# A five-layer graph network on one core: the histogram's rows of two edge columns interleaved, the last chunk's factors kept, chunk 0's own products moved, and a shorter batch-norm chain

## The chip, the cores and the metric

The kernel runs on one core of one Trainium2 chip. The metric is the device time of one execution in microseconds (us). A measurement of this kernel can tell differences above about 0.2% from no change.

## The reference

`x` has 3125 nodes by 256 features, and there are 53125 edges (`src`, `dst`, sorted by `dst`) with four attributes each. What is computed:

```python
h = relu(layernorm(x))
deg = segment_sum(ones, dst); norm = rsqrt(deg)[src] * rsqrt(deg)[dst]
for l in range(5):
    edge_fea = concat([edge_attr[:, 3:] @ ew1[l], edge_attr[:, 0:3] @ ew2[l]])
    agg = segment_sum(norm * (h[src] + edge_fea), dst)
    h = relu(concat([h, agg]) @ mlp_w[l] + mlp_b[l])
    h = (h - mean(h)) * rsqrt(var(h) + 1e-5) * bn_g[l] + bn_b[l]   # over the nodes
    if l != 4: h = relu(h)
out = x + h
```

## The kernel before

The program has three blocks, each on all engines, with the order of every engine's work and every semaphore written out by hand.

**Block 1: degrees and edge codes.** The edges lie as 128 rows of 420. The degrees come from a histogram: each destination is split into a low digit (0 to 63) and a high digit (0 to 48). `hist(t0, b)` on VectorE (L400 to L404) makes, for 42 edge columns, the one-hots `oh_lo` (64 values) and `oh_hi` (49 values) with two comparisons of 2688 and 2058 elements a partition. TensorE then does one product of 64 by 49 for each edge column (L574) and adds all of them up in `banks[0]`. There are 10 such sets of 42 columns and two buffers, so set k waits for the products of set k-2. The one-hots lie as `p (b v t)`: the 42 edge columns are innermost, so a weight load or a moving operand of one column reads values that lie 42 elements (84 bytes) apart:

```python
oh_lo = early(EP, 2 * HCH * LO).rearrange("p (b v t) -> p b v t", b=2, v=LO)          # L140
last = nc.tensor.matmul(banks[0][0:LO, 0:HI], oh_lo[:, b, :, t], oh_hi[:, b, :, t], ...)  # L574
```

After the sets, VectorE makes the edge codes (L413, L414), checks the order of the edges, makes constants, and compares the first two turns of `lane_bc` with the lanes (`match`, L441, six times); only then does it read the histogram (L448), from which degrees, factors (`dst_factor_dram`, `dcol`) and the start of each node follow (L450 to L475). SyncE meanwhile spreads `src_lane_dram` over all partitions (L346, seven pieces, 13.4 MB) and loads the edge attributes (L347). 420 columns of lookups follow (TensorE L598; VectorE L441, L479, L489, L494), which need all of these.

**Block 2: the count matrix.** One-hots of edges in windows of five nodes (VectorE L737, which lie in pairs of tiles: `p (b n v s)` with `s=2` innermost), their products (TensorE L800) and the copies to `countsT` (ScalarE L866).

**Block 3: layer norm, five layers, output.** Features are kept transposed in `hT`, nodes in seven chunks: six of 512 columns and the last (`LAST`) of 64, in f16 as a high and a low part. A layer goes like this:

- VectorE applies the previous batch norm (`affine`, L1059) piece by piece; ScalarE makes the high part of the ReLU (`high_features`, L1196, signal `s_hhi`), VectorE the low part (`low_features`, L1069, signal `s_norm`).
- TensorE makes the messages of each block of 128 nodes (`message`, L1275: 6 products of 256 columns, from both parts, so that it waits for `s_norm`). ScalarE and VectorE write them to `hs` (L1206, L1045, signal `s_parts`).
- For chunk 0, the sums over the edges (L1293, 4 products of 512 columns for each of 25 blocks) are laid between the messages. Then come `own(0)` and `own(LAST)` (L1318: the products of the chunk's own features, 12 each), and for each further chunk its sums (L1306) and its own products.
- VectorE multiplies the sums by `dst_factor` (`combine`, L1099), adds the own products (L1104); ScalarE applies bias and ReLU (L1216); VectorE takes the statistics (L1109). `dst_factor` is one tile, which SyncE loads again for each chunk after the one before was used (`factors_in`, L950 to L953, a DMA of 32 KB for the last chunk).
- After the last chunk: `bn_aggr` of both halves (L1139), eps added (L1141), square root on ScalarE (L1231), reciprocal and a Newton step (L993 to L1000), then scale and shift (L1146, L1147). Each operation waits for the one before it by `s_chain`.

After the last layer the batch norm is applied, TensorE transposes back, VectorE adds `x` (L1166), which SyncE loads again as soon as the last sums are done (L971), and SyncE stores the output (L979).

## Time and profile before

| what | value |
|---|---|
| median of 3 runs | 1174.79 us (1174.31 to 1176.73) |
| the profiled execution, its own time | 1178.15 us |
| its span, first to last instruction | 1176.4 us |
| mean granted TensorE clock | 0.961 of full speed |
| busy: TensorE / its weight loads | 1043.6 us (89%) / 604.2 us (51%) |
| busy: VectorE / ScalarE / GpSimd | 495.4 us (42%) / 271.6 us (23%) / 112.4 us (10%) |

Times of a stage are read in us from the span's start. Block 1 runs to about 147 us, block 2 to about 263 us, the five layers from about 285 to 1157 us. "PE" is the matmul part of TensorE, "PEld" its weight loads, DVE is VectorE, ACT is ScalarE, POOL is GpSimd, SPq is SyncE's queue, which issues DMAs. A row of the timeline may merge several instructions of one kind (x4); the bracket at its end tells how long the engine stood idle before them and whose work ended that. The ends of matmuls are modelled, so a single one looks longer (about 0.2 us) than the distance between two in a stream.

### The profile page before, as it was taken

The numbers are of one execution on the slowest core, as the hardware profiler recorded it, in microseconds if no ns is written. First come the engines' busy times: TensorE is split into PE (matmuls) and PEld (weight loads), VectorE is DVE, ScalarE is ACT, GpSimd is POOL, SyncE is SP. The second block draws the span as 40 slices with busy tenths as digits, with TensorE's granted clock in tenths as the row PEclk, the third lists the DMA queues.
The fourth block names the chain that finished last, engine by engine and source line by source line (L and its number), as shares of the span: only waits on it lengthen the run. The fifth ranks groups of instructions, "written<-read, shape, count | busy, mean of one in ns | idle before, by whom it ended". The sixth has DMA issues, their size and how long they took to land.

```text
span 1176.4 us, 17922 instructions
## 1 busy us (share of the span) xinstructions
PE 1043.6 (89%) x6780; PEld 604.2 (51%) x6780; DVE 495.4 (42%) x843; ACT 271.6 (23%) x569; POOL 112.4 (10%) x85
## 2 busy tenths in 40 slices
PE   4978865557999997999997999997999997999995
PEld 4977854444644444644444644444644444644444
DVE  6577897976321125521125521125521216511115
ACT  4400077876200013300013300013300003300002
POOL 4005067670000000000000000000000000000000
PEclk9999987997999998999998999998999998999997
DMA  7815020001000000000000000000000000000006
GB/s 273 358 24 43 21 30 9 10 1 45 1 9 18 9 9 11 18 15 11 9 9 10 18 16 10 9 9 10 18 18 9 9 9 10 0 18 9 9 9 219
DMA packets 38331, 39.81 MB, mean 34 GB/s; under 512 B 19541, under 2 KB 32753, under 8 KB 37408
## 3 DMA queue, kind: packets, MB, share of 16 engines
q1 hardware_dynamic: 37584, 37.18, 10.1%
q0 software_dynamic: 720, 2.29, 1.2%
q8 instruction: 14, 0.23, 0.1%
q14 instruction: 13, 0.11, 0.0%
HBM read 34.63 MB, written 4.84 MB: 34 GB/s over the span
## 4 chain that ended last, share of the span: by engine, by line
PE 70%; DVE 3%; DMA 1%; ACT 1%; issue 1%; DVEq 0%
PE bank L1306 46%; PE bank L1293 9%; PE bank L1275 8%; PE bank L1318 7%; DMA work<-dst_factor_dram 1%; DVE countsT L1166 1%; DVE work L1099 0%; DVE work L1059 0%; PE bank L1256 0%; ACT hs L1180 0%; ACT hT L1187 0%; DVE hT L1158 0%; DVE stats L1109 0%; DVE small L1139 0%; ACT hT L1216 0%
## 5 line engine op out<-in xcount | busy, mean ns | idle before, releaser
L1306 PE MATMUL bank<-countsT,hs 128*128 (+1 forms) x3000 | 559.1, 348 | 0.0
L1306 PEld LDWEIGHTS bank<-countsT,hs 128*128 128x128 f16 x3000 | 259.5, 98 | 295.0
L1099 DVE TENSOR_TENSOR work<-bank,work 128x512 f32<-128x512 f32 (+1 forms) x70 | 43.6, 623 | 466.9 <-PE bank L1306 448.7
L1216 ACT ACTIVATE hT<-work,small 128x512 f32 (+2 forms) x70 | 46.8, 668 | 610.3 <-DVE work L1104 610.3
L1275 PE MATMUL bank<-work,hT 128*128 128x256 f16 (+1 forms) x750 | 108.0, 286 | 29.0 <-DVE hT L1069 29.0
L1293 PE MATMUL bank<-countsT,hs 128*128 128x512 f16 x500 | 127.4, 380 | 0.0
L1275 PEld LDWEIGHTS bank<-work,hT 128*128 128x128 f16 (+1 forms) x750 | 75.6, 102 | 68.5 <-DVE hT L1069 32.5
L800 PE MATMUL bank<-hT 128*128 128x125 f16 x625 | 51.7, 243 | 45.2 <-DVE hT L737 31.1
L1045 DVE SCALAR_TENSOR_TENSOR hs<-bank,dcol,hs 128x256 f16<-128x256 f32 (+1 forms) x125 | 59.9, 482 | 69.2 <-ACT hs L1206 67.6
L1318 PE MATMUL bank<-hT,work 128*128 (+2 forms) x420 | 84.3, 352 | 0.0
L866 ACT CAST countsT<-bank 128x500 f16<-128x500 f32 (+1 forms) x157 | 78.6, 597 | 20.1 <-PE bank L800 19.9
L1206 ACT ACTIVATE hs<-bank,dcol 128x256 f16<-128x256 f32 (+1 forms) x125 | 59.0, 473 | 103.9 <-PE bank L1275 102.3
L800 PEld LDWEIGHTS bank<-hT 128*128 128x128 f16 x625 | 43.9, 109 | 57.5 <-DVE hT L737 48.7
L1104 DVE SCALAR_TENSOR_TENSOR work<-bank,work 128x512 f32<-128x512 f32 (+1 forms) x70 | 43.7, 625 | 57.3 <-PE bank L1318 55.9
L598 PE MATMUL bank<-hT,countsT 128*128 128x25 f16 x840 | 58.7, 220 | 10.2 <-issue 5.9
L1293 PEld LDWEIGHTS bank<-countsT,hs 128*128 128x128 f16 x500 | 48.5, 98 | 35.9 <-issue 1.0
L598 PEld LDWEIGHTS bank<-hT,countsT 128*128 (+1 forms) x840 | 56.6, 162 | 12.2 <-issue 8.0
L1318 PEld LDWEIGHTS bank<-hT,work 128*128 128x128 f16 x420 | 37.7, 98 | 43.7
L574 PE MATMUL bank<-countsT 128*64 128x49 f16 x420 | 51.0, 308 | 9.7 <-DVE countsT L402 9.7
L574 PEld LDWEIGHTS bank<-countsT 128*64 128x64 f16 x420 | 50.9, 218 | 9.9 <-DVE countsT L402 9.9
L737 DVE TENSOR_TENSOR hT<-lane_pairs,work 128x2048 f16<-128x2048 f16 (+1 forms) x40 | 49.9, 1248 | 7.9 <-PE bank L800 6.4
L737 DVE TENSOR_TENSOR hT<-key_pairs,work 128x2000 f16<-128x2000 f16 (+1 forms) x40 | 51.3, 1283 | 0.0
(166 smaller groups left out, 576.8 us busy)
## 6 DMA issues: line engine op xcount, KB each, us to landing
countsT<-src_lane_dram SPq DMA_DIRECT2D x7, 1920.0 KB, 19.8
work<-dst_factor_dram SPq DMA_DIRECT2D x30, 256.0 KB, 3.2
hs<-in_x SPq DMA_DIRECT2D x1, 3072.0 KB
work<-in_L_gnn_mlp_w SPq DMA_DIRECT2D x5, 512.0 KB, 3.9
countsT<-in_x SPq DMA_DIRECT2D x4, 640.0 KB, 6.6
out<-countsT SPq DMA_DIRECT2D x4, 640.0 KB
edge_weight<-hT SPq DMA_DIRECT2D x7, 120.0 KB, 1.7
hT<-in_edge_attr SPq DMA_DIRECT2D x1, 826.9 KB
```

What stands on the lines that cost most here:

```text
L574: last = nc.tensor.matmul(banks[0][0:LO, 0:HI], oh_lo[:, b, :, t], oh_hi[:, b, :, t], start=False, stop=False)
L598: last = nc.tensor.matmul(look_banks[j][:, t * BLOCKS:(t + 1) * BLOCKS], edges, factors[:, s, :], start=(s == 0), stop=(s == 1))
L737: last = nc.vector.tensor_tensor(made[:, b % 2, 0:pairs], all_of[:, :].rearrange("p (v s) -> p v s", s=2).unsqueeze(1).broadcast_to([P, pa ...
L800: last = nc.tensor.matmul(banks[q % 4][:, m * KEYS:(m + 1) * KEYS], pair_src[:, b % 2, j // 2, :, j % 2], pair_key[:, b % 2, j // 2, :, j ...
L866: nc.scalar.copy(counts3[:, :, q * QUAD * WIN:(q * QUAD + windows) * WIN], banks[q % 4][:, 0:windows * KEYS].rearrange("p (d a) -> p a d", ...
L1045: nc.vector.scalar_tensor_tensor(hs4[0:n, i, 1], banks[4 + i % MB][0:n, 0:D], dcol[0:n, i:i + 1], hs4[0:n, i, 0], ALU.mult, ALU.subtract). ...
L1206: nc.scalar.activation(hs4[0:n, i, 0], banks[4 + i % MB][0:n, 0:D], ACT.Copy, scale=dcol[0:n, i:i + 1]).then_inc(s_hi, 1)
L1216: nc.scalar.activation(hT3[:, h, bass.ds(c * CH, width(c))], summed[:, h, 0:width(c)], ACT.Relu, bias=bias_now[:, h:h + 1]).then_inc(s_rel ...
L1275: last = nc.tensor.matmul(banks[4 + i % MB][0:n, 0:D], part(f, s, i // CB, (i % CB) * P, n), weights[:, ws, 2 + f, :], start=(f == 0 and s ...
L1293: last = nc.tensor.matmul(banks[h][:, 0:CH], hs4[:, i, s, h * P:(h + 1) * P], countsT[:, i * NP:i * NP + CH], start=(i == 0 and s == 0), s ...
L1306: last = nc.tensor.matmul(banks[h][:, 0:w], hs4[:, i, s, h * P:(h + 1) * P], countsT[:, bass.ds(c * CH + i * NP, w)], start=(i == 0 and s ...
L1318: last = nc.tensor.matmul(to, weights[:, ws, f, h * P:(h + 1) * P], part(f, s, c, 0, w), start=(f == 0 and s + ws == 0), stop=(f == HALVES ...
```

## The change

Four edits, independent of each other:

1. **Histogram.** The one-hots lie as `p (b m v s)`, with two edge columns (`s=2`) innermost: a product now reads values that lie 2 elements (4 bytes) apart. The comparisons have the same number of elements; the digits are compared from a table of 128 elements instead of 2688.
2. **Factors of the last chunk.** They are loaded once, into `tail_factor`, before the first layer. `factors_in(.., LAST)` goes, and with it the wait of the last chunk's `combine` for that DMA.
3. **Messages and own products.** A message's four products from the high parts wait for `s_hhi` alone, and its two from the low parts for `s_norm`. `own(0)` moves from behind chunk 0's sums to between the first three messages and these sums. The copy of the bias on VectorE comes behind `affine(l, 2)`.
4. **Batch norm.** The first half is aggregated before the second half's last statistics. ScalarE takes the root from the variance itself, with eps as its bias, beside VectorE's addition of eps and negation of the mean. The Newton step's last product is folded into its end (`bn_gain`), and the shift is one operation a half.

```diff
-        oh_lo = early(EP, 2 * HCH * LO).rearrange("p (b v t) -> p b v t", b=2, v=LO)
-        oh_hi = early(EP + 2 * HCH * LO, 2 * HCH * HI).rearrange("p (b v t) -> p b v t", b=2, v=HI)
+        oh_lo = early(EP, 2 * HCH * LO).rearrange("p (b m v s) -> p b m v s", b=2, v=LO, s=2)
+        oh_hi = early(EP + 2 * HCH * LO, 2 * HCH * HI).rearrange("p (b m v s) -> p b m v s", b=2, v=HI, s=2)
...
-                        last = nc.vector.tensor_tensor(oh[:, b], digit_of[:, 0:size], digit[:, bass.ds(t0, HCH)]
-                                                       .unsqueeze(1).broadcast_to([P, size, HCH]), ALU.is_equal)
+                        own = digit[:, bass.ds(t0, HCH)].rearrange("p (m s) -> p m s", s=2)
+                        last = nc.vector.tensor_tensor(
+                            oh[:, b], digit_of[:, 0:size].unsqueeze(1).broadcast_to([P, HCH // 2, size, 2]),
+                            own.unsqueeze(2).broadcast_to([P, HCH // 2, size, 2]), ALU.is_equal)
...
-                            last = nc.tensor.matmul(banks[0][0:LO, 0:HI], oh_lo[:, b, :, t], oh_hi[:, b, :, t],
+                            last = nc.tensor.matmul(banks[0][0:LO, 0:HI], oh_lo[:, b, t // 2, :, t % 2], oh_hi[:, b, t // 2, :, t % 2],
...
                 weights_in(0)
+                sp.dma_start(tail_factor[:, :], dst_factor_dram[LAST * CH:LAST * CH + TAIL_CH].partition_broadcast(P)).then_inc(s_tf, 16)
+                sp.wait_ge(s_tf, 16)
...
                     with sp.Fori(1, LAST) as c:
                         factors_in(l * NCH + c, c)
-                    factors_in(l * NCH + LAST, LAST)
...
-                        if h == 0:
-                            dve.wait_ge(s_df, 16 * n + 16)
-                        nc.vector.tensor_tensor(summed[:, h, 0:w], banks[h][:, 0:w], dst_factor[:, 0:w],
+                        if w < CH:
+                            factor = tail_factor[:, 0:w]
+                            dve.wait_ge(s_tf, 16)
+                        else:
+                            factor = dst_factor[:, 0:w]
+                            if h == 0:
+                                dve.wait_ge(s_df, (l * LAST + c) * 16 + 16)
+                        nc.vector.tensor_tensor(summed[:, h, 0:w], banks[h][:, 0:w], factor,
...
-                    chunk_stats(n0 + LAST, LAST, 0, TAIL)
+                    chain(chunk_stats(n0 + LAST, LAST, 0, TAIL))
+                    nc.vector.memset(bn_shift, 0.0)
+                    nc.vector.bn_aggr(bn_mv[:, 0], stats4[:, 0].rearrange("p c s -> p (c s)"))
                     chain(chunk_stats(n0 + LAST, LAST, 1, TAIL))
-                    nc.vector.memset(bn_shift, 0.0)
-                    for f in range(HALVES):
-                        last = nc.vector.bn_aggr(bn_mv[:, f], stats4[:, f].rearrange("p c s -> p (c s)"))
-                    chain(last)
-                    nc.vector.tensor_scalar(bn_v, bn_mv[:, :, 1], EPS, None, ALU.add).then_inc(s_bnvar, 1)
+                    nc.vector.memset(bn_less, 0.0)
+                    nc.vector.bn_aggr(bn_mv[:, 1], stats4[:, 1].rearrange("p c s -> p (c s)")).then_inc(s_bnvar, 1)
                     dve.wait_ge(s_bnvar, l + 1)
+                    nc.vector.tensor_scalar(bn_v, bn_mv[:, :, 1], EPS, None, ALU.add)
+                    chain(nc.vector.tensor_scalar(bn_less, bn_mv[:, :, 0], -1.0, None, ALU.mult))
                     dve.wait_ge(s_bnroot, l + 1)
...
-                    newton(bn_v, bn_r, bn_t, aff[:, 1, cols], bn_scale, chain)
-                    chain(nc.vector.scalar_tensor_tensor(bn_t, bn_mv[:, :, 0], -1.0, bn_scale, ALU.mult, ALU.mult))
-                    chain(nc.vector.tensor_tensor(bn_shift, bn_t, aff[:, 2, cols], ALU.add))
+                    chain(nc.vector.reciprocal(bn_r, bn_r))
+                    nc.vector.tensor_tensor(bn_gain, bn_r, aff[:, 1, cols], ALU.mult)
+                    chain(nc.vector.scalar_tensor_tensor(bn_t, bn_r, -0.5, bn_v, ALU.mult, ALU.mult))
+                    chain(nc.vector.tensor_tensor(bn_t, bn_t, bn_r, ALU.mult))
+                    chain(nc.vector.scalar_tensor_tensor(bn_scale, bn_t, 1.5, bn_gain, ALU.add, ALU.mult))
+                    for f in range(HALVES):
+                        last = nc.vector.scalar_tensor_tensor(bn_shift[:, f:f + 1], bn_scale[:, f:f + 1], bn_less[:, f:f + 1],
+                                                              aff[:, 2, bass.ds(l * HALVES + f, 1)], ALU.mult, ALU.add)
+                    chain(last)
...
-                    nc.scalar.activation(bn_r, bn_v, ACT.Sqrt).then_inc(s_bnroot, 1)
+                    nc.scalar.activation(bn_r, bn_mv[:, :, 1], ACT.Sqrt, bias=eps_now[:, :]).then_inc(s_bnroot, 1)
...
-                    n = nodes(i)
-                    if block_piece(i) is not None:
-                        pe.wait_ge(s_norm, l * NPC + block_piece(i) + 1)
-                    for f in range(HALVES):
-                        for s, ws in PASSES:
+                    n, piece = nodes(i), block_piece(i)
+                    for s in range(2):
+                        if piece is not None:
+                            pe.wait_ge((s_hhi, s_norm)[s], l * NPC + piece + 1)
+                        for f in range(HALVES):
+                            for ws in range(2 - s):
...
                     for i in range(MB):
                         message(l, i)
+                    own(0)
                     for i in range(BLOCKS):
...
-                    n0 = l * NCH
-                    own(0)
                     own(LAST)
```

TensorE at the start of a layer, before (`ew_now` are the edge weights, `work` holds the weights, `hT` the features):

```order
L1264 MATMUL bank<-work,ew_now 8x256 [waits s_ewnow]
L1264 MATMUL bank<-work,ew_now 8x256
L1272 ISA
L1275 MATMUL bank<-work,hT 128x256 [waits s_norm]
L1275 MATMUL bank<-work,hT 128x256 x5
L1272 REGISTER_ALU
L1275 MATMUL bank<-work,hT 128x256 [waits s_norm]
L1275 MATMUL bank<-work,hT 128x256 x11
L1286 ISA
L1291 ISA [waits s_parts]
L1293 MATMUL bank<-countsT,hs 128x512 [waits s_scaled0]
```

and with the change:

```order
L1298 MATMUL bank<-work,hT 128x256 [waits s_hhi]
L1298 MATMUL bank<-work,hT 128x256 x3
L1298 MATMUL bank<-work,hT 128x256 [waits s_norm]
L1298 MATMUL bank<-work,hT 128x256
L1295 REGISTER_ALU
L1298 MATMUL bank<-work,hT 128x256 [waits s_hhi]
L1298 MATMUL bank<-work,hT 128x256 x3
L1298 MATMUL bank<-work,hT 128x256 [waits s_norm]
L1298 MATMUL bank<-work,hT 128x256 x7
L1313 MATMUL bank<-hT,work 128x512 x12
L1322 ISA
L1327 ISA [waits s_parts]
```

The first wait of a message is now for the high parts, and the 12 products of `own(0)` (L1313 here) stand ahead of the first wait for `s_parts`.

TensorE at the end of chunk 0, before:

```order
L1293 MATMUL bank<-countsT,hs 128x512 [waits s_ewparts,s_parts]
L1293 MATMUL bank<-countsT,hs 128x512 x3
L1318 MATMUL bank<-hT,work 128x512 x12
L1318 MATMUL bank<-hT,work 128x64 x12
L1325 UNCONDITIONAL_BRANCH
L1325 ISA
L1306 ISA [waits s_scaled0]
```

and with the change:

```order
L1329 MATMUL bank<-countsT,hs 128x512 [waits s_ewparts,s_parts]
L1329 MATMUL bank<-countsT,hs 128x512 x3
L1313 MATMUL bank<-hT,work 128x64 x12
L1348 UNCONDITIONAL_BRANCH
L1348 ISA
L1342 ISA [waits s_scaled0]
```

Between the last sums of chunk 0 and the wait for `s_scaled0` only the 12 products of 64 columns are left.

## Rows read from the trace of the kernel before

**Rows 1.** The page, chain that ended last: share of the span by engine.

```profile
PE 70%; DVE 3%; DMA 1%; ACT 1%; issue 1%; DVEq 0%
```

**Rows 2.** Timeline, histogram: start us, us, engine, line, operation, tiles, idle before.

```profile
14.00 5.44 DVE L402 TENSOR_TENSOR countsT<-countsT,hT 128x2688 f16<-128x2688 f16 x4
...
16.89 51.02 PE L574 MATMUL bank<-countsT 128*64 128x49 f16 x420 [9.74 <-DVE countsT L402]
...
52.84 2.70 DVE L402 TENSOR_TENSOR countsT<-countsT,hT 128x2688 f16<-128x2688 f16 x2 [2.38 <-PE bank L574]
57.93 2.70 DVE L402 TENSOR_TENSOR countsT<-countsT,hT 128x2688 f16<-128x2688 f16 x2 [2.38 <-PE bank L574]
60.55 0.45 DVE L413 CAST countsT<-countsT 128x420 f32<-128x420 int32 x1
...
69.31 0.19 DVE L448 COPY hT<-bank 64x49 f32<-64x49 f32 x1
```

**Rows 3.** Timeline, counts stage: one-hots in pairs, and their products.

```profile
157.34 1.22 DVE L737 TENSOR_TENSOR hT<-lane_pairs,work 128x2048 f16<-128x2048 f16 x1
...
164.62 1.12 PE L800 MATMUL bank<-hT 128*128 128x125 f16 x16 [0.67 <-DVE hT L737]
```

**Rows 4.** Group by shape, sums of the last chunks: busy us, mean ns of one, idle before.

```profile
L1306 PE MATMUL bank<-countsT,hs 128*128 128x64 f16 x500 | 15.4, 193 | 0.0
```

**Rows 5.** Windows in the histogram: length, busy us by engine, PEclk, DMA share, GB/s.

```profile
54.00:55.00 1.00, 1.00 (x11) 1.00 (x10) 1.00 (x2) 0.00 (x0) 0.00 (x0) 1.00 0.81 306
55.00:56.00 1.00, 1.00 (x10) 1.00 (x10) 0.54 (x1) 0.00 (x0) 0.00 (x0) 1.00 0.02 7
```

**Rows 6.** Lookups: first products and one read of them (timeline); a window there.

```profile
75.50 6.93 PE L598 MATMUL bank<-hT,countsT 128*128 128x25 f16 x105 [3.18 <-DVE hT L475]
...
106.43 1.07 DVE L489 TENSOR_TENSOR countsT<-bank,countsT 128x500 f32<-128x500 f32 x1
...
76.00:78.00 2.00, 2.00 (x36) 2.00 (x34) 0.90 (x2) 0.00 (x0) 0.00 (x0) 1.00 0.31 0
```

**Rows 7.** Window after the lookups, and the first products after it (timeline).

```profile
145.00:150.00 5.00, 0.00 (x0) 0.00 (x0) 3.46 (x6) 0.06 (x1) 2.25 (x2) 0.84 0.32 15
...
150.01 1.86 PE L800 MATMUL bank<-hT 128*128 128x125 f16 x16 [5.46 <-DVE hT L737]
```

**Rows 8.** Timeline, end of the first layer and start of the second.

```profile
450.81 0.28 PE L1306 MATMUL bank<-countsT,hs 128*128 128x64 f16 x4
...
452.40 0.23 DVE L1099 TENSOR_TENSOR work<-bank,work 128x64 f32<-128x64 f32 x1 [2.16 <-DMA work<-dst_factor_dram]
...
453.40 0.21 DVE L1099 TENSOR_TENSOR work<-bank,work 128x64 f32<-128x64 f32 x1
...
454.28 0.21 DVE L1109 BATCH_NORM_STATS2 stats<-hT 128x6 f32<-128x53 f32 x1 [0.29 <-ACT hT L1216]
...
455.31 0.20 ACT L1231 ACTIVATE small<-small 128x2 f32<-128x2 f32 x1 [1.07 <-DVE small L1141]
455.62 0.17 DVE L993 RECIPROCAL small<-small 128x2 f32<-128x2 f32 x1 [0.34 <-ACT small L1231]
...
457.28 1.38 DVE L1059 TENSOR_SCALAR work<-hT,small 128x128 f32<-128x128 f32 x4 [0.32 <-DVE small L1147]
457.91 0.42 ACT L1196 ACTIVATE hT<-work 128x256 f16<-128x256 f32 x1 [2.40 <-DVE work L1059]
...
459.27 3.70 PE L1275 MATMUL bank<-work,hT 128*128 128x256 f16 x18 [7.21 <-DVE hT L1069]
```

**Rows 9.** Timeline, end of chunk 0 of the second layer.

```profile
498.98 0.69 DVE L1099 TENSOR_TENSOR work<-bank,work 128x512 f32<-128x512 f32 x1 [1.91 <-PE bank L1293]
499.01 3.10 PE L1318 MATMUL bank<-hT,work 128*128 128x512 f16 x24
```

**Rows 10.** Last stage: the DMAs that read x again, and one window behind them.

```profile
1151.94 4.23 SPq L971 DMA_DIRECT2D countsT<-in_x  x5
...
1157.00:1158.00 1.00, 0.00 (x0) 0.00 (x0) 0.81 (x4) 0.70 (x1) 0.00 (x0) 0.50 1.10 347
```

More of the change, by code:

```diff
@@ L1268, in message @@
                 def message(l, i):
[L1270 to L1277 removed]
+                    n, piece = nodes(i), block_piece(i)
[4 more added lines that the diff above has]
+                            for ws in range(2 - s):
+                                last = nc.tensor.matmul(banks[4 + i % MB][0:n, 0:D], part(f, s, i // CB, (i % CB) * P, n),
+                                                        weights[:, ws, 2 + f, :], start=(f == 0 and s + ws == 0),
+                                                        stop=(f == HALVES - 1 and s == 1))
                     last.then_inc(s_msg, 1)
```

43 lines of the change are left out of this document (23 added, 20 removed).

## The prediction

> **What bounds the kernel now.** I read the page's chain of waits first, then the timeline at the places that the diff touches, then groups by shape and windows where a price was missing. TensorE holds 70% of the chain that ended last [rows 1]; so an edit of another engine pays only where TensorE stands and waits for it, and an edit of TensorE pays only where nothing else is right behind. The sums of a layer are TensorE's own work and are not made less. What is left are four places: the histogram, the end of each layer, the start of each layer, and the output.
>
> **Edit 1, the histogram.** VectorE makes a set of one-hots in 2.70 us and then stands idle for 2.38 us until TensorE frees the buffer; sets start 5.09 us apart (52.84 to 57.93), and TensorE spends 51.02 us on 420 products, 121 ns each [rows 2]. The bound is TensorE. With values 4 bytes apart the nearest row is the counts stage, whose operands lie just so: 16 products with 128 weight columns and 125 moving ones last 1.12 us; less the modelled tail of 0.22 us that is 0.90/15 = 60 ns each [rows 3]. The histogram has 64 and 49 columns, so 60 ns or less: 2.52 us a set. Then VectorE is next. Its new form is that of the one-hots in pairs, 2048 elements in 1.22 us, or 0.60 ns each [rows 3]; the old form has 2688 + 2058 = 4746 elements in 2.70 us, 0.57 ns each, and the first two sets, for which it waits for nothing, take 5.44 us, 2.72 each [rows 2]. I take 2.72. Ten sets end at 14.00 + 27.2 = 41.2 us instead of 60.55, where the next operation starts: **-19.35 us**. TensorE ends one set later, near 44, and its result is read only after 8.76 us of other work of VectorE (60.55 to 69.31 [rows 2]), so it is covered. Below stands nothing at all (121 ns stay, 0 us), above the same -19.35, since VectorE holds it.
>
> The Trainium skill (SBUF — State Buffer, section Door 1: The DMA port swizzle) says that reads which change to a new 16-byte line each time pay, and that 8 steps of bf16 are free; the old 84-byte step breaks that and the new one keeps it. The trace bears it out only in part: the lookups read their weights 120 bytes apart, and 105 of them last 6.93 us, 66 ns each [rows 6]. By the rule the sum is as above; by that row alone a wide step is no reason for 121 ns, and the edit would give nothing (second rival).
>
> What is queued behind. The lookups need the spread lanes and the attributes: the DMAs that carry them still move 306 GB/s at 54 to 55 us and 7 GB/s at 55 to 56 [rows 5]. TensorE's first lookup at 75.50 [rows 6] comes to 56.1, just behind. So this wait doesn't appear, but nothing more could be had. SyncE's queue is moved past nothing. TensorE, though, now stands idle from about 44 to 50 and nearly so to 56. After such a gap (145 to 150, granted clock 0.84 in the mean, on the way to the 1.2 GHz level) 16 products took 1.86 us where they later take 1.12 [rows 7, 3]. The lookups would begin so; VectorE works beside them and hides a part: **+1.0 us**, between 0 and +2.8. The 2560 elements less for GpSimd's table are free: the first comparison starts at 14.00 for other reasons.
>
> **Edit 2, the last chunk's factors.** Its sums are done at 451.09 (450.81 + 0.28), but VectorE waits 2.16 us for the DMA and scales the first half at 452.40, the second at 453.40 [rows 8]. Without the DMA the first half is scaled while the second is still being summed (50 products of 64 columns, 31 ns each by 15.4 us/500 [rows 4]), and the second at 451.2: 2.2 us earlier. What is late next is TensorE's last sum, so no more is had. **-2.2 us** a layer. The one load before the first layer holds SyncE for some 3 us, when nothing waits for it.
>
> **Edit 4, batch norm.** From the last statistics (454.28) to the affine (457.28) are 3.00 us; the reciprocal starts at 455.62 [rows 8]. One aggregate (0.25) and the addition of eps ahead of the root (0.2) leave the path: the reciprocal comes 0.93 after the statistics instead of 1.34. Behind it stood six dependent steps at 0.195 (455.62 to 456.80 for the start of the last); now there are reciprocal, gain, t, t, scale, and two shifts, of which two starts are only 0.1 behind their forerunner: 1.0 instead of 1.17. **-0.6 us** a layer. A root taken beside the addition could end first; then the negation holds the reciprocal, by 0.1 at most.
>
> Together 2.8 us for each of the four inner layer ends: **-11.2 us**. At the fifth it is another thing. The reads of `x` start when the last sum is done (1151.94), as before, and 16 DMA engines are full: 347 GB/s at a share of 1.10 [rows 10]. 3.2 MB read and 3.2 MB written at that rate take 18.4 us of the 24.5 that are left to 1176.4, the rest being issue, landing and small gaps. Earlier results only close gaps: **-1.0 us**, between 0 and -2.8.
>
> **Edit 3, messages and own products.** The first message starts at 459.27 after 7.21 us of idleness, 1.99 behind the affine; ScalarE has the high parts at 458.33 (457.91 + 0.42) [rows 8], so the message can start 0.9 us earlier. `own(0)` is 12 products of 0.216 us, 2.6 us of work whether ahead of the sums or behind them; TensorE has hardly a gap after its first message, so the move itself gives nothing. It takes a cover away, though. VectorE scales chunk 0 at 498.98 for 0.69 us while TensorE does its 24 own products from 499.01 on [rows 9]; only then do chunk 1's sums need `s_scaled0`. Now 12 products of 64 columns (0.37 us) cover 0.7: a stall of +0.4. Net **-0.5** for four layers; the first one, whose features come from the layer norm, has the stall alone: -2.0 + 0.4 = **-1.6 us**. The bias copy (0.16) goes behind, on VectorE, and nothing waits for it.
>
> The sum: -19.35 + 1.0 - 11.2 - 1.0 - 1.6 = **-32.15 us** against the profiled execution's 1178.15 (span 1176.4), so 1146.0. The median of the three runs lies 3.36 below; against it 1174.79 - 32.15 = **1142.6 us**.
>
> **Rivals.**
> - *TensorE stays the bound of the histogram* (chance 0.15). Its pace need only be above 2.72/42 = 65 ns. For: its weights have 64 columns, those of the rows at 60 and 31 ns have 128, and the narrow load is not in the trace with a small step. At 80 ns a set is 3.36 us and eight sets lose 0.64: +5.1, 1147.7.
> - *The 121 ns are not the layout's* (0.07). A fixed cost for each weight load and each product would stay: edit 1 gives 0, and no cold start follows. -11.2 - 1.0 - 1.6 = -13.8: 1161.0. Against: 500 pairs of load and product at 31 ns each [rows 4]. The Trainium skill (TensorE: Matmul & The Clock Gate, back-to-back issue gap) has such a cost, 62 ns of sequencer for a matmul if it decodes them; two of them are 124, close to 121. The trace disagrees with its 31 ns.
> - *TensorE stays at 2.4 GHz over the layer ends* (0.20). The idle gap shrinks from 7.21 by 2.8 + 0.9 to 3.5 us. The first 18 products now take 3.70 us, 206 ns each for 256 columns, the 1.2 GHz level; at the other they are half as long, less what they wait for the features. -1.2 more at each of four starts: 1137.8. For: ahead of the lookups TensorE is idle for 3.18 us and the clock is 1.00 behind it [rows 6]. Against: after 5.46 and 7.21 us it was low [rows 7, 8], and 3.5 is a little more than the one row for it.
> - *Slower* (0.02). The inner run of two elements makes VectorE's comparison slow. The dearest row of the kind reads PSUM, 500 elements in 1.07 us, 2.1 ns each [rows 6]: 4746 elements take 10.2 us a set, ten end at 116 instead of 60.55, +55.5 - 13.8 = +41.7, 1216.5. It decides from 6.0 us a set on, where the loss eats the other 13.8. Against: the one-hots in pairs, same form, at 0.60 ns [rows 3].
>
> **How the numbers follow.** The forecast has 0.56, the rivals 0.15, 0.07, 0.20 and 0.02. The low end is the forecast with the clock kept (-4.8), no cold start (-1.0), the last layer's full 2.8 (-1.8) and some 3 us of chance in where stalls of instruction loads fall: 1132. The high end is the forecast with 80 ns (+5.1), the dearer cold start (+1.8), +1 at four starts, and the same 3: 1156. Outside lie the second and the last rival and the corners. A measurement tells 0.2% from no change; within it no case lies, and I leave 0.01 for it. Slower is the last rival alone, 0.02.
>
> **What the profile after would show.** Edit 1: the comparisons 2.7 us apart and without idle time, the histogram read at 50 us (L448 before), the first lookup at 56. Edit 2: no wait for a DMA at the last chunk, its second half scaled within 0.2 us of the last sum. Edit 4: 2.4 us from the last statistics to the affine. Edit 3: the first message 1.1 us behind the affine, and a gap of 0.4 us ahead of chunk 1's sums. Output: DMA share near 1 from the reads to the end, and the stage from the last sum to the end some 1 us shorter, not 2.8. The forecast is wrong if the comparisons still wait for TensorE, if VectorE waits at 56 for the attributes, or if the block starts later than 147 - 18.4 = 128.6 by more than a few us because the lookups lose it again.

## The result, and the profile after

| what | before | after |
|---|---|---|
| median | 1175.76 us (4 runs, 1174.31 to 1176.89) | 1144.34 us (4 runs, 1141.55 to 1145.7) |
| the profiled execution, its own time | 1178.15 us | 1141.55 us |
| its span | 1176.4 us | 1139.8 us |

The ratio is 0.973, with a 95% interval of 0.9707 to 0.9753: 31.4 us by the medians, against a forecast of 32.15. The two profiles differ by more, 36.6 us, since before's profiled execution is slower than all four of its runs and after's is the fastest of its own. That difference is laid out here, each part between two events of the traces:

| stretch | before | after | difference | forecast |
|---|---|---|---|---|
| start to TensorE's first lookup | 75.50 | 53.20 | -22.30 | -19.35 |
| first lookup to the row that ends the lookups | 70.50 | 69.15 | -1.35 | +1.0 |
| from there to the layer norm (block 2) | 121.38 | 116.97 | -4.41 | 0 |
| layer norm to the last statistics of layer 1 | 186.90 | 185.72 | -1.18 | -1.8 |
| four further layers | 700.25 | 691.23 | -9.02 | -13.2 |
| last statistics of layer 5 to the end | 21.87 | 23.53 | +1.66 | +1.2 |

So a sum that came out within 1 us hides a histogram that gave 3 us more than I said and layers that gave 4.8 us less (-1.18 - 9.02 against -15.0). The lookups and block 2 differ from one execution to the next of the same kernel (experiments 10 and 12), so their two rows are mostly chance. Over all profiles of this study the lookups end at 148.0 us in the mean of the five with the old histogram and at 125.1 in the mean of the nine with the new one: edit 1 is worth about 22.9 us there. With block 2 taken as equal, -22.9 - 1.2 - 9.0 + 1.7 is -31.4, near what the medians say.

**The chain** of waits, on the page of after, holds TensorE for 72% of the span [rows 1 has 70%]:

```profile
PE 72%; DVE 2%; ACT 1%; issue 1%; DMA 1%; SPq 0%; DVEq 0%
```

**The histogram**, timeline of VectorE and TensorE, kernel after:

```profile
11.58 6.91 DVE L406 TENSOR_TENSOR countsT<-countsT,hT 128x2688 f16<-128x2688 f16 x5
...
38.26 0.45 DVE L418 CAST countsT<-countsT 128x420 f32<-128x420 int32 x1
...
47.02 0.19 DVE L453 COPY hT<-bank 64x49 f32<-64x49 f32 x1
...
57.40 0.42 DVE L484 TENSOR_TENSOR countsT<-countsT,hT 128x500 f16<-128x500 f16 x1 [4.25 <-DMA hT<-in_edge_attr]
...
38.40 2.44 PE L579 MATMUL bank<-countsT 128*64 128x49 f16 x42 [0.20 <-DVE countsT L406]
40.66 0.23 PE L582 MATMUL bank<-zeros 128*64 128x49 f16 x1
...
53.20 8.97 PE L603 MATMUL bank<-hT,countsT 128*128 128x25 f16 x139 [3.18 <-DVE hT L480]
```

Ten sets take 26.68 us (38.26 - 11.58), 2.67 each, and VectorE has no wait in them [rows 2]. The bracket is now TensorE's, 0.20 us: 42 products last (2.44 - 0.22)/41 = 54 ns each, where they took 121. The histogram is read at 47.02, not at 50: VectorE also began 2.42 us sooner. And a wait stands there that the forecast said would not appear: VectorE waits 4.25 us for the attributes. TensorE doesn't; it goes on with lookups at 53.20, 64 ns each (8.97/139) after 6.38 and 3.18 us of idleness, with the granted clock at 1.00 all the way from 44 to 60 us, so the cold start didn't happen [rows 6 have 66 ns].

**Why VectorE began sooner.** The timeline of VectorE and GpSimd in the first microseconds, kernel before:

```profile
4.62 2.58 DVE L386 TENSOR_SCALAR countsT<-countsT 128x420 int32<-128x420 int32 x1 [2.80 <-DMA countsT<-in_src]
...
9.55 1.78 DVE L394 TENSOR_SCALAR countsT<-countsT 128x420 int32<-128x420 int32 x1
...
3.30 3.55 POOL L284 IOTA countsT<- 128x2688 f16 x1
...
9.58 1.53 POOL L298 IOTA lane_pairs<- 128x256 f16 x1
```

and the same of after:

```profile
4.49 0.64 DVE L389 TENSOR_SCALAR countsT<-countsT 128x420 int32<-128x420 int32 x1 [2.67 <-DMA countsT<-in_src]
...
3.30 0.84 POOL L287 IOTA countsT<- 128x128 f16 x1
```

The reader should compare ends. GpSimd's big table ends at 6.85 and VectorE's first operation at 7.20; its `lane_pairs` ends at 11.11 and VectorE's L394 at 11.33. An operation that lasts 0.64 us in the kernel after lasts 2.58 beside the big table. (Nor is 0.64 its time alone: it ends at 5.13, 0.23 behind a short table of GpSimd, and L390, of the same shape, takes 0.38.) These ends suggest that the operation doesn't run slower but is held until GpSimd is through; experiment 2 tests it. The Trainium skill (SBUF — State Buffer, section Who interferes with whom) has it that VectorE's copies, casts and scalar operations can take a pair of ports that GpSimd shares, and that whoever comes second is blocked for the whole instruction. By that rule these ends should follow GpSimd's ends, and the trace agrees, with 0.35 and 0.22 us between them. Who came second can be read in the first pair alone (GpSimd starts at 3.30, VectorE at 4.62); the starts of the second, 9.55 and 9.58, are too close to tell.

**The end of a layer**, timeline of after, first layer:

```profile
424.13 0.22 DVE L1114 TENSOR_TENSOR work<-bank,tail_factor 128x64 f32<-128x64 f32 x1
...
425.04 0.21 DVE L1124 BATCH_NORM_STATS2 stats<-hT 128x6 f32<-128x53 f32 x1
...
425.67 0.29 ACT L1253 ACTIVATE small<-small,eps_now 128x2 f32<-128x2 f32 x1 [0.67 <-DVE small L1155]
...
426.06 0.17 DVE L1161 RECIPROCAL small<-small 128x2 f32<-128x2 f32 x1 [0.16 <-ACT small L1253]
426.26 0.16 DVE L1162 TENSOR_TENSOR small<-small,aff 128x2 f32<-128x2 f32 x1
426.53 0.16 DVE L1163 SCALAR_TENSOR_TENSOR small<-small 128x2 f32<-128x2 f32 x1
...
427.12 0.35 DVE L1167 SCALAR_TENSOR_TENSOR small<-small,aff 128x1 f32<-128x1 f32 x2
427.79 1.38 DVE L1069 TENSOR_SCALAR work<-hT,small 128x128 f32<-128x128 f32 x4 [0.32 <-DVE small L1167]
428.43 0.42 ACT L1218 ACTIVATE hT<-work 128x256 f16<-128x256 f32 x1 [2.46 <-DVE work L1069]
...
428.90 0.67 PE L1298 MATMUL bank<-work,hT 128*128 128x256 f16 x4 [3.84 <-ACT hT L1218]
```

The second half is scaled at 424.13, when the last sum is just done, with no bracket for a DMA [rows 8 have 2.16]. From the last statistics to the affine are 2.75 us, where 3.00 stood [rows 8] and 2.4 was forecast: the reciprocal starts 1.02 behind the statistics (forecast 0.93, before 1.34), and the affine 1.73 behind the reciprocal (before 1.66). The first message starts 1.11 behind the affine, as forecast, and its releaser is ScalarE's high part (L1218), no longer VectorE's low one. TensorE's idle gap is 3.84 us instead of 7.21.

**The price of the moved own products**, timeline of after at the end of chunk 0, second layer:

```profile
471.54 0.69 DVE L1114 TENSOR_TENSOR work<-bank,work 128x512 f32<-128x512 f32 x1 [1.93 <-PE bank L1329]
471.56 0.51 PE L1313 MATMUL bank<-hT,work 128*128 128x64 f16 x12
...
472.38 0.82 PE L1342 MATMUL bank<-countsT,hs 128*128 x3 [0.30 <-DVE work L1114]
```

Twelve short products now lie beside the scaling, where 12 long ones and 12 short ones lay [rows 9]; chunk 1's sums wait for it.

**The output**, windows of after:

```profile
1122.00:1126.00 4.00, 3.82 (x20) 3.85 (x21) 3.91 (x12) 1.27 (x3) 0.00 (x0) 0.55 1.10 348
1130.00:1134.00 4.00, 0.11 (x2) 0.00 (x0) 0.89 (x3) 0.00 (x0) 0.00 (x0) 0.81 0.99 348
```

The DMA share is near 1 from the reads until 1134 us [rows 10]. From the issue of the first read to the end pass 24.43 us, where 24.45 passed before: of the 1.0 us forecast for the fifth layer's end nothing came.

### The profile page after: what moved, and what is told of

The parts are those of the page before. It is cut to its first block, busy times and chain, and to the rows that moved or that the text cites. A ratio compares the mean times of both kernels' runs of the same rounds, so it can differ in the third digit from the quotient of the medians.

```text
span 1139.8 us, 17914 instructions
## 1 busy us (share of the span) xinstructions
PE 1016.1 (89%) x6780; PEld 574.3 (50%) x6780; DVE 494.2 (43%) x854; ACT 272.1 (24%) x569; POOL 100.8 (9%) x85
## 4 chain that ended last, share of the span: by engine, by line
PE 72%; DVE 2%; ACT 1%; issue 1%; DMA 1%; SPq 0%; DVEq 0%
PE bank L1342 48%; PE bank L1329 9%; PE bank L1298 8%; PE bank L1313 7%; DMA countsT<-in_x 1%; DVE work L1114 1%; PE bank L1278 0%; SPq L979 0%; ACT hs L1202 0%; DVE stats L1124 0%; ACT hT L1209 0%; DVE work L1069 0%; PE bank L1286 0%; DVE hT L1035 0%; ACT hT L1238 0%
## 5 line engine op out<-in xcount | busy, mean ns | idle before, releaser
L1114 DVE TENSOR_TENSOR work<-bank,work 128x512 f32<-128x512 f32 x60 | 41.4, 691 | 459.2 <-PE bank L1342 449.9
L1298 PEld LDWEIGHTS bank<-work,hT 128*128 128x128 f16 (+1 forms) x750 | 74.5, 101 | 57.0 <-ACT hT L1218 19.3
L1313 PE MATMUL bank<-hT,work 128*128 (+2 forms) x420 | 86.8, 357 | 0.0
L1313 PEld LDWEIGHTS bank<-hT,work 128*128 128x128 f16 x420 | 38.3, 99 | 44.1 <-issue 2.1
L1124 DVE BATCH_NORM_STATS2 stats<-hT (+2 forms) x70 | 43.1, 615 | 0.0
L1079 DVE SCALAR_TENSOR_TENSOR hT<-work,hT 128x1024 f16<-128x1024 f32 (+3 forms) x32 | 31.2, 974 | 10.2 <-ACT hT L1218 9.6
```

Of the source, the lines that this page charges most:

```text
L1114: nc.vector.tensor_tensor(summed[:, h, 0:w], banks[h][:, 0:w], factor, ALU.mult).then_inc(s_scaled[h], 1)
L1298: last = nc.tensor.matmul(banks[4 + i % MB][0:n, 0:D], part(f, s, i // CB, (i % CB) * P, n), weights[:, ws, 2 + f, :], start=(f == 0 and s ...
L1313: last = nc.tensor.matmul(to, weights[:, ws, f, h * P:(h + 1) * P], part(f, s, c, 0, w), start=(f == 0 and s + ws == 0), stop=(f == HALVES ...
```

## The experiments

Each profile is one execution; the ratios come from runs of the kernel before on the same chip. Where a time stands without a ratio it is from a profile. A gain given for the whole is the ratio's, which can differ by 1 us from that of the medians.

**1. The histogram alone**: edit 1 on the kernel before.

> The kernel before with the interleaved rows and the small digit table alone. Theory (the histogram's gain is passed on, less a wait for the edge attributes): comparisons 2.7 us apart without a wait, the first of them near 11.6 instead of 14.0, the histogram read near 47 instead of 69.3, VectorE waiting 3 to 5 us at the start of the lookups for the attributes; 18 to 19 us saved at that point, and 18 to 23 in the whole. Rival (the last 4 to 5 us of the measured total come from the layers): at most 18.5 in the whole, since this kernel has none of the layer edits.

Median 1157.23 us against 1181.91, ratio 0.9792 (0.9768 to 0.9816). VectorE's first comparison is at 11.58, the sets end at 38.26, TensorE's first lookup is at 53.17, 22.33 before that of the kernel before, and the profile's span is 19.4 us shorter. The ratio is worth 24.6 us (21.7 to 27.4), mostly above the 18 to 23 expected, and the rival's 18.5 is out. The gain is passed on. In this profile all of it was there before the first lookup; the lookups then took 4.0 us more than before (74.5 instead of 70.5), which is less than one and the same kernel scatters there (experiment 12).

**2. The histogram with the big table still made.**

```diff
+                nc.gpsimd.iota(spare_table, [[1, LO], [0, HCH]], base=0, channel_multiplier=0,
+                               allow_small_or_imprecise_dtypes=True).then_inc(s_digits, 1)
```

> As the first, but GpSimd still makes the table of 2688 elements, which nothing reads, ahead of its other tables. Theory (VectorE's preparation ran 2.4 us sooner because GpSimd was done with its tables sooner): the first comparison is back at 13.9 to 14.4, the comparisons still 2.7 apart, the histogram read near 49.5; the wait for the attributes shrinks by the same 2.4 us, so the total is within 0.5 us of the first kernel's. Rival (the earlier start came by chance, or from the smaller operand): the first comparison stays at 11.6. Second rival (the 2.4 us are passed on): the total is 2.4 us longer than the first kernel's.

Median 1158.01, ratio 0.9809 (0.9785 to 0.9833): no difference from experiment 1 that can be told. The start shows the mechanism, though. Timeline, VectorE and GpSimd:

```profile
4.62 3.38 DVE L390 TENSOR_SCALAR countsT<-countsT 128x420 int32<-128x420 int32 x1 [2.80 <-DMA countsT<-in_src]
...
14.81 1.69 DVE L407 TENSOR_TENSOR countsT<-countsT,hT 128x2688 f16<-128x2688 f16 x1
...
4.12 3.55 POOL L288 IOTA countsT<- 128x2688 f16 x1
```

The table is made 0.82 us later than in the kernel before, behind the small one, and VectorE's first operation ends 0.80 later (8.00, where GpSimd ends at 7.67). So VectorE is held by GpSimd's instruction and the first comparison moves with it, to 14.81 from 11.58. That is more than the 13.9 to 14.4 expected, since the big table now stands behind the small one; the rival, 11.6, falls. At the lookups the 3.2 us are gone: VectorE's wait for the attributes is 0.57 us instead of 4.52, and the lookups end at 127.68 and 127.63.

**3. The last chunk's factors alone**: edit 2 on the kernel before.

> The kernel before with the last chunk's factors kept, alone. Theory (what the wait for the DMA cost, less what the output gives back): the last statistics 2.2 us sooner in each layer against the last sum, 2.2 x 4 for the four inner layer ends and 0 to 1 at the fifth, 9 to 10 us in the whole. Rival (the last sums themselves come later because their buffer is freed as before, so half of it is lost): 4 to 5 us.

Median 1174.42, ratio 0.9928 (0.99 to 0.9955), -8.5 us (-5.3 to -11.8), which takes in the 9 to 10 expected; the profile's parts (2.36 + 4.64 - 1.86 = 5.1) lie nearer to the rival's 4 to 5, so the runs don't decide between them. In the profile the first layer's end comes 2.36 us sooner after the layer norm. The four further layers are only 4.64 us shorter in sum (695.61 against 700.25), 1.2 each, and the output takes 1.86 us more. The missing 1 us a layer has two parts. From chunk 1's scaling to the next last statistics a layer is 1.75 us shorter, not 2.2. And from the last statistics to chunk 0's scaling it is 0.6 longer, which is TensorE's speed: its idle gap shrinks from 7.0 to 7.6 us to 5.0 to 5.7, but its busy time under a granted clock of 0.50, the 1.2 GHz level, grows from 15.2 us to 20.2 over the four starts (three other profiles with these layers unchanged have 14.9, 14.9 and 16.9). In the timeline:

```profile
457.86 4.06 PE L1283 MATMUL bank<-work,hT 128*128 128x256 f16 x18 [4.96 <-DVE hT L1072]
```

The same 18 products lasted 3.70 us behind a gap of 7.21 [rows 8].

**4. The batch-norm chain alone**: edit 4 on the kernel before.

> The kernel before with the shorter batch-norm chain alone. Theory (what the trace of the change shows): last statistics to affine 2.75 us instead of 3.00, so 0.25 for four layers, 1 us in the whole and no difference that can be measured. Rival (the prediction's step): 2.4 us instead of 3.00, 2.4 to 3 us in the whole.

Median 1178.41, ratio 0.9964 (0.9945 to 0.9984), -4.2 us (-1.9 to -6.5), more than either expectation. The chain itself explains less than half of it: last statistics to affine are 2.58, 3.08, 3.08 and 2.78 us, where 3.00, 3.55, 3.52 and 3.22 stood. That is 0.42 to 0.47 a layer, and 0.25 to 0.45 in the kernel after, not 0.6. The root takes 0.29 us instead of 0.20 in both. `bn_t` starts 0.08 behind the gain here, as forecast, but 0.27 in the first layer of after. In the profile the four layers are 1.4 us shorter (698.84 against 700.25); where the rest of the 4.2 us comes from isn't shown.

**5. Messages that wait for the high parts alone**: this half of edit 3 on the kernel before, without the move of `own(0)`.

> The kernel before with the messages' split wait and the later bias copy alone (chunk 0's own products stay where they were). Theory: the first message starts 0.9 to 1.1 us sooner behind the affine, but TensorE is then at the 1.2 GHz level for as much longer, since the clock comes back no sooner: the busy time at the low level grows by 0.5 to 1 us a layer start, and chunk 1's sums start 0.2 to 0.6 us sooner; 1 to 2.5 us in the whole. Rival (the low level ends as much sooner as the messages start): 0.9 a layer start, 3.6 in the whole.

Median 1176.72, ratio 0.9991 (0.9975 to 1.0007): nothing that can be told, and the rival's 3.6 us is out. The first message comes 0.86 us sooner behind the last statistics in the mean of four starts (4.43 instead of 5.29). The gap at the first start is 6.31 us instead of 7.21, and the work at the low level is 18.0 us where the unchanged starts have 14.9 to 16.9, so some of the 0.86 us is likely given back.

**6. The kernel after with `own(0)` at its old place.**

```diff
                         message(l, i)
-                    own(0)
...
+                    own(0)
                     own(LAST)
```

> The kernel after with own(0) back behind chunk 0's sums, all else kept. Theory (the prediction's step: the move takes a cover away and gives nothing): no gap ahead of chunk 1's sums, 0.3 to 0.5 us a layer less between the affine and chunk 1's sums, 1.5 to 2.5 us faster than the kernel after. Rival (own(0) ahead of the sums fills time in which TensorE would wait for the first parts of hs, under the full clock): 0.5 us a layer slower than the kernel after.

Median 1144.38, ratio 0.9717 (0.9684 to 0.9749), not to be told from after's 0.973. Neither the 1.5 to 2.5 us expected nor the rival's 0.5 a layer the other way appears. The profile shows the step itself. From a scaling of chunk 0 to that of chunk 1 pass 14.17 to 14.76 us in experiment 6 and 12.05 to 12.43 in after; four of them sum to 57.29 and 48.61, a difference of 2.17 each. All 24 last 3.10 us [rows 9] and the 12 short ones that stay 0.51, so 12 long ones are 2.59. So the lost cover costs 0.4 us a layer. The four layers are 0.63 us shorter with `own(0)` back (690.60 against 691.23, and 691.4 in three further profiles of these layers), the first one 1.1 (184.61 against 185.72).

**7. The attributes awaited later**: the kernel after; VectorE waits for them only when the second turn of lookups is made.

```diff
-                dve.wait_ge(s_attr, 32)
                 block_onehot(0, 0)
...
                 lookups(0, True, True, False)
+                dve.wait_ge(s_attr, 32)
```

> The kernel after with VectorE's wait for the edge attributes moved from ahead of the lookups to ahead of the first weighing. Theory (the 4.25 us in which VectorE waits for them are lost to the whole): the first one-hot of the lookups at 53.2 if only the attributes held it, or at 54 to 56 if the last spread of lanes is next; the end of the lookups 1 to 4 us sooner. Rival (TensorE or instruction loads bound the first lookups anyway): the lookups start sooner and end at the same time as in the kernel after.

Median 1143.12, ratio 0.9714 (0.9672 to 0.9755): no difference that can be told. The timeline shows where the 4.35 us went, VectorE:

```profile
53.05 0.41 DVE L484 TENSOR_TENSOR countsT<-countsT,hT 128x500 f16<-128x500 f16 x1
55.79 0.89 DVE L446 TENSOR_SCALAR countsT<-countsT,hT 128x2560 f16<-128x2560 f16 x1 [2.33 <-DMA countsT<-src_lane_dram]
```

VectorE starts at 53.05 and meets the other DMA, that of the lanes, 2.33 us later. The remaining 2 us are no longer visible at the end of the lookups (123.12 against 122.35), because the products' readers (L494) stand longer. The group by line of e7, with the idle time before it:

```profile
L494 DVE TENSOR_TENSOR countsT<-bank,countsT 128x500 f32<-128x500 f32 x21 | 22.8, 1086 | 10.0 <-remote 8.1 <-PE bank L603 1.9
```

and of after:

```profile
L494 DVE TENSOR_TENSOR countsT<-bank,countsT 128x500 f32<-128x500 f32 x21 | 22.8, 1085 | 7.8 <-remote 5.4 <-PE bank L603 2.4
```

"remote" idle time is what no engine's work explains. Taken off both ends (123.12 - 8.1 = 115.0, 122.35 - 5.4 = 117.0) the 2 us are there, and the seven other kernels with the new histogram stand at 117.3 to 119.0. So the wait likely is worth 2 us, less than the scatter of these stalls; that is worked out, not shown by the medians.

**8. TensorE's gap filled**: the kernel after, with 13 products of zeros behind the last sums, about 2.5 us of work. They are extra work and change no value.

```diff
                     sums(n0 + LAST, LAST, 1)
+                    for m in range(13):
+                        nc.tensor.matmul(banks[4][:, 0:GCH], zeros16[:, 0:P], zeros16[:, :], start=True, stop=True)
```

> The kernel after with 13 products of zeros (448 columns each, 2.4 us, into a bank that the messages overwrite) behind the last sums of each layer. Theory (the clock falls because TensorE is idle for 4 us there, and the first 3 to 6 us of each layer's work run at the low level): no low level at the four layer starts, messages, own products and first sums at full pace, 1 to 2.5 us a layer, 4 to 9 us faster than the kernel after. Rival (these messages wait for the features, not for the clock): the low level gone and the layers as long as before, within 1 us.

Median 1141.49 (1137.93 to 1144.1), ratio 0.9681 (0.9644 to 0.9717). The intervals of this and of after's 0.973 overlap, so it is likely but not proven faster. The gaps shrink from 3.84 to 4.36 us to 1.38 to 1.90, and at three of four starts the granted clock stays at 1.00. Windows of 12 us at the start of the third and the fourth layer, after:

```profile
601.00:613.00 12.00, 11.35 (x59) 6.50 (x60) 7.99 (x17) 5.79 (x10) 0.00 (x0) 0.76 0.00 0
774.00:786.00 12.00, 10.96 (x53) 5.95 (x54) 7.68 (x17) 5.07 (x10) 0.00 (x0) 0.72 0.00 0
```

and with the gap filled:

```profile
606.00:618.00 12.00, 10.50 (x67) 6.31 (x68) 9.39 (x19) 6.26 (x11) 0.00 (x0) 1.00 0.00 0
778.00:790.00 12.00, 10.77 (x59) 6.12 (x60) 8.13 (x18) 5.79 (x10) 0.00 (x0) 0.86 0.00 0
```

The four layers together fall from 691.23 to 688.11 us, 3.1, and I had expected more of them. Halving what work stood at the low level (17.3 us before, 3.3 now) would give 7; experiment 9 bears on where the rest stays.

**9. The gap filled and `own(0)` back.**

> The changed kernel with both edits of the earlier runs: TensorE's gap at a layer's end filled with 13 products of zeros behind the last sums, and own(0) behind chunk 0's sums again. Theory (the two gains are different ones: the filled gap keeps the clock up at most starts, worth 3 us over the layers; own(0) at its old place takes away the stall of 0.4 us ahead of chunk 1's sums in five layers, worth 1.75): layers 4.5 us shorter than after's in sum (their distances 172.39, 173.42, 173.72 and 171.70 become 171.3 or less each in the mean of the four), the median 2 to 6 us below that of the changed kernel run in the same call. Rival (own(0) behind the products of the filled gap was what let them end in time, or each gain eats the other, since both act at the layer's start): no more than e8 gave, 2.9 us below after or less, and the low clock comes back at one start or more beyond e8's one.

Median 1146.4 against 1146.6 for the kernel after beside it on the same chip (experiment 10), ratio 0.9709 (0.9682 to 0.9736). The theory falls and the rival holds. The four layers take 690.51 us, much as in experiment 6 (690.60) and 2.4 more than with the gap filled alone, although the clock stays up at two starts of four. The gaps are those of experiment 8 (1.38, 1.90, 1.88 and 1.56 us), but the clock falls at the second and the fourth here and at the third there, so the length of the gap alone doesn't tell at which. From the last statistics to chunk 0's scaling pass 178.43 us in sum, and 178.53 in experiment 6 without the zeros, though the work at the low level falls from 15.5 to 6.7 us. The timeline of TensorE at the first start, at full clock, shows what takes the place of the slow work:

```profile
434.15 0.91 PE L1298 MATMUL bank<-work,hT 128*128 128x256 f16 x6 [0.29 <-DVE hT L1079]
435.44 1.05 PE L1298 MATMUL bank<-work,hT 128*128 128x256 f16 x8 [0.38 <-DVE hT L1079]
436.90 0.60 PE L1328 MATMUL bank<-countsT,hs 128*128 128x512 f16 x2 [0.41 <-DVE hs L1055]
...
439.10 0.61 PE L1328 MATMUL bank<-countsT,hs 128*128 128x512 f16 x2 [0.52 <-DVE hs L1055]
```

TensorE runs at full clock and waits for VectorE, for features (0.29, 0.38) and for copies of messages (0.41, 0.52). In after `own(0)` stands between the messages and these sums, 2.6 us of work for just that time. So the move of `own(0)`, worth nothing by itself (experiment 6), is, by these profiles, what lets a filled gap pay.

**10 and 12. Both kernels again, unchanged.**

> The changed kernel once more, unchanged, beside e9 and for a second profile of it. Theory (the 4.4 us less from the flag row to the layer norm, 116.97 instead of 121.38, and the lookups' 5.4 us of stall instead of 9 are chance of where loads of instructions fall, and no part of the change): the two stages come out otherwise in this execution in at least one of the two, by over 1 us; median 1142 to 1147, ratio 0.973. Rival (they belong to this kernel's code and come again): 117.0 and 122.35 minus 57.4 = 65 us again within 0.3 us, and then 4.4 us of the result are the change's after all.

> The kernel before once more, unchanged, for a second profile of it. Theory (stalls for instruction loads fall by chance, with each execution): flag row to layer norm differs from 121.38 us by over 1 us, or the lookups' end from 146.00 by over 1 us. Rival (they belong to the code): both as before within 0.3 us, as they were in the six kernels that showed 121.0 to 121.4 in the first of these stages.

After: median 1146.6 against 1181.8, ratio 0.9716 (0.9689 to 0.9743), which is the first result again within the intervals. Profiles: TensorE's first lookup at 53.21, the lookups end at 125.01 (122.35 in its first profile), and block 2 takes 116.98 us, as there. Before: the lookups end at 151.60 instead of 146.00, and block 2 takes 116.99 instead of 121.38. That settles the line of the first table that the change had no reason for: the same kernel shows both values. Of the fourteen profiles of this study five have 116.97 to 116.99, and nine, with the old and with the new code, 121.0 to 121.4. Group by line, products of block 2, first profile of before and then its second:

```profile
L800 PE MATMUL bank<-hT 128*128 128x125 f16 x625 | 51.7, 243 | 45.2 <-DVE hT L737 31.1 <-ACT countsT L866 13.9
```

```profile
L800 PE MATMUL bank<-hT 128*128 128x125 f16 x625 | 50.9, 241 | 41.7 <-DVE hT L737 31.8 <-ACT countsT L866 9.6
```

The difference is 4.3 us of waiting for ScalarE's copies, and the timelines show whom ScalarE waits for. Before's first profile:

```profile
165.38 7.54 POOL L680 TENSOR_SCALAR work<-work 8x320 f16<-8x320 f32 x1 [2.64 <-ACT work L882]
173.01 7.11 POOL L682 TENSOR_SCALAR work<-work,high_sign 8x320 f16<-8x320 f16 x1
...
182.26 0.42 ACT L882 COPY work<-bank 8x320 f32<-8x320 f32 x1 [8.44 <-POOL countsT L686]
```

and the same two operations of GpSimd in its second, as late behind the end of the lookups (19.4 us):

```profile
170.97 1.29 POOL L680 TENSOR_SCALAR work<-work 8x320 f16<-8x320 f32 x1 [4.88 <-ACT work L882]
172.35 2.39 POOL L682 TENSOR_SCALAR work<-work,high_sign 8x320 f16<-8x320 f16 x1
```

All nine long profiles have one such pair of 7.2 to 7.7 and 7.1 us, with a wait of ScalarE of 8.3 to 8.5 us behind it; in the five short ones none of these operations lasts over 2.41 us. In before's first profile VectorE makes one-hots almost without a break from 165.6 to 179.2 us, beside both, so it is likely the hold of experiment 2 the other way round, GpSimd held by VectorE. That isn't tested, nor is it known what decides in which execution it happens. The lookups scatter likewise: "remote" is 9.2 us in before's first profile and 12.9 in its second, and 5.4 and 7.7 in those of after.

**11. The output without the reads of `x`**: the kernel after; the DMAs that load `x` again are left out, so VectorE adds what its buffer happens to hold. Its waits for them go too; it waits once for the last sums instead.

```diff
-                    sp.dma_start(x_again[:, i0:i1], x[i0 * P:i1 * P, :].rearrange("(i p) f -> p i f", p=P)).then_inc(s_xr[g], 16)
```

> The changed kernel without the DMAs that read x again at the end; VectorE adds what its buffer happens to hold, so the output's addition of x is left out, and nothing else. Theory (the output is bound by 16 full DMA engines, which is why edits 2 and 4 gave back 1.7 to 1.8 us there): with half the bytes the stage from the last statistics to the end shrinks from 23.53 us to 18 to 20, and what is left is VectorE's 25 additions of 0.37 us and the last store. Rival (VectorE and TensorE bound it, the reads only fill time beside them; VectorE waited 0.24 us for x in all): 23.5 within 0.5 us.

From the last statistics to the end pass 21.36 us instead of 23.53. Neither number was met: half of the bytes are gone and only 2.2 us with them. (The one execution took 1147.25 us in all, against 1144.08 for after's profiled one beside it; its block 2 was one of the long ones.) Windows of the run:

```profile
1132.00:1136.00 4.00, 4.00 (x25) 3.19 (x25) 3.99 (x12) 0.00 (x0) 0.00 (x0) 0.81 0.92 306
1136.00:1140.00 4.00, 1.66 (x10) 0.89 (x10) 2.44 (x8) 0.00 (x0) 0.00 (x0) 1.00 1.00 341
```

VectorE is full (3.99 of 4 us) while the stores move 306 to 341 GB/s beside it. VectorE's 25 additions take 8.95 us in one piece there and 9.27 with the gap for `x` in after. The other 1.9 us lie behind them: from the last addition to the end pass 7.05 us instead of 8.90, as the queue of DMAs has less left to do. My statement that the output is bound by the DMAs was right for some 2 us and wrong as a whole.

## Why the prediction came out, and where its steps missed

- **Edit 1: mis-sized, 22.3 us instead of 19.35.** The mechanism held. TensorE's new pace (54 ns, forecast 60 or less) and VectorE's (2.67 a set, forecast 2.72, worth 0.5) were right in kind: the bound went from TensorE to VectorE. The step that failed is the sentence that the smaller table is free and the first comparison at 14.00 "starts for other reasons". Its reason was the table: 2.42 us (experiments 1 and 2). Three rivals fell here: a floor above 65 ns, a fixed 121 ns, and slow comparisons.
- **What is queued behind: wrong.** "So this wait doesn't appear": it is 4.25 us, one of the signs by which the prediction called itself wrong. VectorE came 2.9 us sooner than forecast, and the attributes landed at 57.3 instead of between 55 and 56. The price is small, at most 2 us (experiment 7), as the lanes come little earlier and TensorE works in that time.
- **Cold start of the lookups, +1.0: absent.** 64 ns a product from the first on and the granted clock at 1.00, behind two gaps of 6.38 and 3.18 us with a few products between them.
- **Edit 2, -2.2 a layer: right at the first layer, and 1.84 by the rest of the sums in the others.** The fifth was lost to the output: +1.66 there (+1.32 between the second profiles of both kernels) against +1.2.
- **Edit 4, -0.6: mis-sized, 0.39 in the mean of four.** I had no row for a root that takes a bias (0.29 us instead of 0.20), and one of the starts that I counted 0.1 behind their forerunner came 0.27 behind it in the first layer.
- **Edit 3.** The first message comes 4.04 us behind the last statistics in the mean of four instead of 5.29: 1.25, of which 0.39 is edit 4's and 0.86 this edit's, forecast 0.9. The lost cover is 0.4 to 0.5, forecast 0.4.
- **The sum of a layer, -3.3 forecast, -2.25 measured.** The terms above give -1.84 - 0.39 - 0.86 + 0.5 = -2.6; the last 0.3 is likely the clock, which the forecast held the same in every start. It isn't: the work at the 1.2 GHz level was 15.2 us in before's first profile, 16.9 in its second, 17.3 and 17.4 in those of after, and 20.2 in experiment 3. Half of the growth, 1.0 us over four starts, is what it would cost; as before's own two profiles lie 1.7 apart, part of that is chance. The rival in which the clock stays up over layer ends didn't come at gaps of 3.84 to 4.36 us; with gaps of 1.38 to 1.90 it came at five of eight starts (experiments 8 and 9).
- **The total.** 31.4 us by the medians is near 32.15 by luck, as errors of both signs met: the histogram gave 3 more and its cold start (+1.0) didn't come, the layers gave 4.8 less. What the profiles show beyond (36.6) is mostly block 2's 4.4 us, which fall by chance in either kernel (experiments 10 and 12). The 3 us that the range allowed for stalls of instruction loads were about the right size for such chance, but no run shows that the stalls are that.

What stays open is what the "remote" stalls of VectorE are, and what decides whether two operations of GpSimd are held in block 2. The same kernel shows different values of both, so they aren't the change's.

## What to carry to other kernels

When an operation looks longer than its like, look at what ends together with it on the other engines before calling its start given; a table made by GpSimd can hold VectorE. When a gap of TensorE is shortened but not closed, count in the slow work behind it, which can grow; and where the clock does stay up, look at what TensorE waits for next, since it may take the gain (experiment 9). And lay a profile's difference out stretch by stretch, with a second profile of each kernel, before crediting an edit with it.

## What the runs showed of the hardware

- A weight load of 64 columns and a product of 49 take 54 ns together where values lie 4 bytes apart, and 121 ns where they lie 84 apart. Yet lookups with 128 weight columns 120 bytes apart take 64 ns. A wide step alone is no reason for 121 ns, and the runs don't tell what is.
- VectorE's scalar operation of 420 int32 elements lasts 0.64 us beside short tables of GpSimd and 2.58 and 3.38 beside one that ends later; it ends 0.33 to 0.35 us behind the long table each time.
- How much work at a layer's start runs at 1.2 GHz varies from start to start: 2.9 to 5.7 us behind gaps of TensorE of 6.8 to 7.6 us (two profiles of the kernel before), 4.9 to 5.3 behind gaps of 5.0 to 5.7, 3.1 to 5.9 behind gaps of 3.8 to 4.4, and behind gaps of 1.4 to 1.9 none at five of eight starts and 3.3 to 3.4 at the other three.
- One and the same kernel spends 116.99 or 121.38 us in block 2, and 70.5 or 76.1 us in its lookups. The long block 2 has two operations of GpSimd of 8x320 elements that last over 7 us each beside VectorE's one-hots, instead of at most 2.4.
